# Shared down product one group later, a new order of the parts in a step, and expert weights loaded seven experts ahead

**Profile.** One profiled execution on the slowest core, in us unless ns is written; L12 is line 12 of the kernel. 1 busy time (PEld: TensorE's weight loads), 2 busy tenths in 40 slices (PEclk: granted clock), 3 DMA queues, 4 the chain that ended last, 5 costly groups with the idle time before them and its releaser, 6 DMA issues.

```text
span 990.4 us, 25326 instructions
## 1 busy us (share of the span) xinstructions
PE 854.4 (86%) x5295; PEld 741.9 (75%) x5296; DVE 590.2 (60%) x1909; ACT 561.5 (57%) x1449; POOL 560.1 (57%) x445
## 2 busy tenths in 40 slices
PE   1688888878888866589999999999999989879994
PEld 1577777767777755478888888888888867768883
DVE  2588879868888755245555555555555544335552
ACT  2798978877887641235555555555555544425552
POOL 3127776774776665346656656666665545526564
PEclk9989999998999887699999999999999998989997
DMA  8466676654556335766666677766666887877573
GB/s 276 171 222 230 231 257 224 240 210 170 205 203 218 125 112 168 203 152 107 104 107 107 104 164 120 161 108 106 104 109 106 198 224 168 206 245 115 97 107 41
DMA packets 90253, 161.47 MB, mean 163 GB/s; under 512 B 11872, under 2 KB 76000, under 8 KB 86624
## 3 DMA queue, kind: packets, MB, share of 16 engines
q0 software_dynamic: 41728, 63.04, 34.4%
q1 hardware_dynamic: 47616, 97.09, 30.7%
q10 hardware_dynamic: 864, 0.84, 0.4%
HBM read 73.51 MB, written 87.41 MB: 162 GB/s over the span
## 4 chain that ended last, share of the span: by engine, by line
PE 57%; DMA 14%; DVE 9%; ACT 8%; issue 7%; SPq 3%; POOL 1%; POOLq 0%; DVEq 0%; ACTq 0%
PE bank L1187 16%; PE bank L1188 15%; PE bank L1189 15%; DMA ring<-split_w 6%; PE bank L1243 4%; PE bank L1273 4%; DMA ring<-in_weights 3%; DVE sxl L951 2%; DVE shl L963 2%; DMA xl<-lists 2%; ACT ring L629 1%; ACT ring L637 1%; PE bank L1161 1%; DMA out<-ysb,dest 1%; POOL lists L536 1%
## 5 line engine op out<-in xcount | busy, mean ns | idle before, releaser
L570 POOL DMA_INDIRECT out<-ysb,dest x208 | 323.6, 1556 | 257.4 <-ACT ysb L735 183.2
L536 POOL DMA_INDIRECT lists<-ring,pos x192 | 200.8, 1046 | 125.7 <-DVE pos L945 66.4
L1059 DVE TENSOR_TENSOR xTl<-bank,xTh 128x256 fp32r<-128x256 f32 x208 | 88.4, 425 | 195.1 <-ACT xTh L719 173.5
L724 ACT ACTIVATE hTh<-bank 128x256 fp32r<-128x256 f32 x208 | 79.8, 384 | 215.2 <-PE bank L1273 214.3
L1187 PE MATMUL bank<-ring,xTh 128*128 x416 | 187.1, 450 | 5.4 <-DVE xTl L1059 4.6
L1188 PE MATMUL bank<-ring,xTh 128*128 x416 | 168.2, 404 | 0.0
L1189 PE MATMUL bank<-ring,xTl 128*128 x416 | 167.9, 404 | 0.0
L1065 DVE TENSOR_TENSOR hTl<-bank,hTh 128x256 fp32r<-128x256 f32 x208 | 88.4, 425 | 85.7 <-ACT hTh L724 85.2
L1187 PE MATMUL bank<-ring,hTh 128*128 x416 | 135.0, 325 | 0.3 <-DVE hTl L1065 0.3
L719 ACT ACTIVATE xTh<-bank 128x256 fp32r<-128x256 f32 x208 | 79.9, 384 | 90.4 <-PE bank L1243 90.3
L1189 PE MATMUL bank<-ring,hTl 128*128 x416 | 117.5, 283 | 0.0
(11 more groups left out here) (148 smaller groups left out, 1694.3 us busy)
## 6 DMA issues: line engine op xcount, KB each, us to landing
xl<-lists SPq DMA_DIRECT2D x208, 136.5 KB, 2.1
split_w<-ring SPq DMA_DIRECT2D x14, 1536.0 KB, 5.9
ring<-split_w SPq DMA_DIRECT2D x14, 1536.0 KB, 6.6
ring<-in_weights SPq DMA_DIRECT2D x17, 768.0 KB, 7.9
X<-in_x POOLq DMA_DIRECT2D x16, 512.0 KB, 7.6
out<-X SPq DMA_DIRECT2D x16, 512.0 KB, 6.0
out<-ysb,dest POOLq DMA_INDIRECT x208, 3.9
lists<-ring,pos POOLq DMA_INDIRECT x192
```

The lines of the kernel that those rows point to most:

```text
L536: nc.gpsimd.indirect_dma_start(out=lists, out_offset=bass.IndirectOffsetOnAxis(ap=pos[p][:, i:i + 1], axis=0), in_=x2[p][:, j, :], in_offs ...
L570: nc.gpsimd.indirect_dma_start(out=rows, out_offset=bass.IndirectOffsetOnAxis(ap=dest[u][:, 0:1], axis=0), in_=ysb[u][:], in_offset=None, ...
L724: nc.scalar.activation(hTh[:, u % 2].rearrange("p k t -> p (k t)"), p_hT[u % 2][:, 0:FF], ACT.Copy).then_inc(s_hh, 1)
L1059: nc.vector.tensor_tensor(xTl[:, u % 2].rearrange("p k t -> p (k t)"), p_xT[u % 2][:, 0:D], xTh[:, u % 2].rearrange("p k t -> p (k t)").bi ...
```

**Starting point.**

| what | before |
|---|---|
| median of 3 runs | 996.52 us |
| the profiled execution's own time | 992.49 us |
| its span in the trace | 990.4 us |
| TensorE matmul busy | 854.4 us (86%) |
| VectorE busy | 590.2 us (60%) |
| ScalarE busy | 561.5 us (57%) |
| GpSimd busy | 560.1 us (57%) |
| share of TensorE in the chain that ended last | 57% |
| share of DMA in that chain | 14% |

**Task.**

```python
x = x + _L0_gnn_ref(_layernorm(x), adj, W, a)
x = x + _L0_ffn_ref(_layernorm(x), gate_w, expert_bias, ...)
# _L0_gnn_ref
h = einsum('bnf,fo->bno', X, W)                      # 256 -> 128
e = leaky_relu(h @ a[0] + swapaxes(h @ a[1], 1, 2), 0.2) + NEG * (1 - adj)
out = concatenate([softmax(e) @ h, h], axis=-1)
# _L0_ffn_ref, on 8192 tokens
shared_out = swiglu(xf @ shared_gate_up.T) @ shared_down.T
affinity = sigmoid(xf @ gate_w.T)
_, sel = top_k(affinity + expert_bias, 3)
gating = sel_aff / (sel_aff.sum(-1) + 1e-9)
hidden = swiglu(einsum('td,efd->tef', xf, expert_gate_up))   # 256 -> 256, of the chosen experts
out = shared_out + sum over k of gating * (hidden @ expert_down.T)
```

**Patch.** The shared down product and its addition and store move from lag -1 to lag -2, and TensorE does the down product early in a step. ScalarE, VectorE and TensorE run their parts in another order (the norm of the first layer moves on ScalarE from lag 3 to 4, the slope from lag 3 at the end of a step to lag 2 at its start). The ring is loaded seven experts ahead in place of three: after the first five list tiles SyncE issues the loads of experts 2 to 7 at once, then goes on with the list tiles, and a later load is looked at five slots behind. A slot's wait for weights is read from a new row of the table; slots of experts 2 to 7 wait for all six loads.

```diff
-VALUES = 5
+VALUES = 6
 AHEAD = 5
 BUFS = 8
...
-LATE = 1
 KEPT = 2
-PREFETCH = 3
+PREFETCH = RING - 1
+BEHIND = 5
...
-        def late_groups(eng, body):
-
-            for n in range(GROUPS, GROUPS + LATE):
-                body(n, n % 4, n // 4)
+        def first_late(eng, body):
+
+            body(GROUPS, 0, GROUPS // 4)
+
+        def second_late(eng, body):
+
+            body(GROUPS + 1, 1, GROUPS // 4)
...
-            stages(sp, (2, expert_weights), (-1, store_group))
+            stages(sp, (2, expert_weights), (-2, store_group))
...
             def next_expert(m):
                 first = sp.value_load(table[0:1, 2, bass.ds(m, 1)], min_val=0, max_val=1)
-                done = m - PREFETCH if isinstance(m, int) else sp.to_reg(m - PREFETCH)
                 with sp.If(first == 1):
                     e = sp.value_load(table[0:1, 0, bass.ds(m, 1)], min_val=0, max_val=E - 1 - PREFETCH)
 
-                    if not (isinstance(m, int) and m <= PREFETCH):
-                        sp.wait_ge(s_const, 16 * CONSTS)
-                        sp.wait_ge(s_dn, done)
+                    sp.wait_ge(s_dn, m)
                     sp.wait_ge(s_w, 16 * (e + PREFETCH))
                     sp.dma_start(ring[:, bass.ds((e + PREFETCH) % RING, 1)].squeeze(1).bitcast(F32),
                                  split_w[bass.ds(e + (PREFETCH - KEPT), 1)].squeeze(0)).then_inc(s_w, 16)
...
             for m in range(AHEAD):
                 load_tile(m, m)
-            stages(sp, (-1, store_group), groups=late_groups)
-            for e in range(KEPT, PREFETCH):
+            stages(sp, (-2, store_group), groups=first_late)
+            stages(sp, (-2, store_group), groups=second_late)
+            for e in range(KEPT, RING):
                 sp.dma_start(ring[:, e].bitcast(F32), split_w[e - KEPT]).then_inc(s_w, 16)
 
             def step_b(j, u, r):
                 if listed(j, AHEAD):
                     load_tile(j + AHEAD, (u + AHEAD) % 8)
-                if listed(j, 0):
-                    next_expert(j)
+                if listed(j, -BEHIND):
+                    next_expert(j - BEHIND)
 
             each_tile(sp, step_b)
+            for m in range(SLOTS + DRAIN - BEHIND, SLOTS):
+                next_expert(m)
...
-            stages(act, (0, copy_x2T), (-1, shared_silu), (3, norm1), (0, exp_logits), (2, exp_scores), (3, copy_xnT),
-                   (4, guess), (1, guess_last), (2, split_next), (-1, high0), (2, copy_probT), (-1, high1), (3, copy_h),
-                   (1, norm2), (0, rows_high), (3, split_shared), (3, slope), by_four=(norm2,))
-            stages(act, (-1, shared_silu), (-1, high0), (-1, high1), groups=late_groups)
+            stages(act, (2, slope), (0, copy_x2T), (2, exp_scores), (2, split_next), (0, exp_logits), (-1, shared_silu),
+                   (3, copy_xnT), (4, guess), (1, guess_last), (2, copy_probT), (0, rows_high), (1, norm2), (-1, high0),
+                   (-1, high1), (3, copy_h), (4, norm1), (3, split_shared), by_four=(norm2,))
+            stages(act, (-1, shared_silu), (-1, high0), (-1, high1), groups=first_late)
...
-            stages(dve, (1, add_graph0), (2, attention0), (1, add_graph1), (2, attention1), (1, add_graph2), (4, stats1_0),
-                   (1, add_graph3), (-1, gated0), (4, stats1_1), (0, route0), (4, deviation), (1, deviation_last),
-                   (0, route1), (-1, gated1), (0, route2), (0, route3), (4, newton0), (1, newton0_last), (0, route4),
+            stages(dve, (1, add_graph0), (1, add_graph1), (2, attention0), (2, attention1), (-2, sum0), (4, stats1_0),
+                   (-2, sum1), (1, add_graph2), (4, stats1_1), (1, add_graph3), (4, deviation), (1, deviation_last),
+                   (0, route0), (0, route1), (0, route2), (0, route3), (4, newton0), (1, newton0_last), (0, route4),
                    (4, newton1), (1, newton1_last), (0, route6), (4, newton2), (1, newton2_last), (0, route7),
-                   (4, newton3), (1, newton3_last), (-1, low0), (0, route8), (0, route9), (0, route10), (-1, low1),
-                   (2, split_next), (3, split_shared), (-1, sum0), (0, route11), (-1, sum1), (0, rows_low), (0, positions0),
-                   (0, route12), (0, positions1), (0, positions2), by_four=(stats1_0, route10, route12, positions2))
+                   (4, newton3), (1, newton3_last), (0, route8), (-1, gated0), (0, route9), (0, route10), (-1, gated1),
+                   (2, split_next), (0, route11), (0, route12), (3, split_shared), (-1, low0), (-1, low1),
+                   (0, rows_low), (0, positions0), (0, positions1), (0, positions2),
+                   by_four=(stats1_0, route10, route12, positions2))
...
+            nc.vector.tensor_scalar(ej[:, 7], ej[:, 0], 1.0, None, ALU.is_ge)
+            nc.vector.tensor_scalar(tv[:, 5], ej[:, 0], float(KEPT), float(16 * RING), ALU.is_ge, ALU.mult)
+            nc.vector.tensor_scalar(ej2[:, 0], ej[:, 0], 1.0, 16.0, ALU.add, ALU.mult)
             nc.vector.tensor_scalar(tv[:, 0], ej[:, 0], float(E - 1), None, ALU.min).then_inc(s_tb, 1)
             dve.wait_ge(s_tb, 9)
             nc.vector.scalar_tensor_tensor(ej[:, 5], ej[:, 2], float(P), ej[:, 4], ALU.mult, ALU.add)
             nc.vector.tensor_copy(tv[:, 4], ej[:, 3])
-            nc.vector.tensor_tensor(tv[:, 2], ej[:, 3], ej[:, 6], ALU.mult).then_inc(s_tb, 1)
+            nc.vector.tensor_tensor(ej2[:, 2], ej[:, 7], ej[:, 6], ALU.mult)
+            nc.vector.tensor_tensor(ej2[:, 1], ej2[:, 0], tv[:, 5], ALU.max).then_inc(s_tb, 1)
             dve.wait_ge(s_tb, 10)
+            nc.vector.tensor_tensor(tv[:, 2], ej2[:, 2], ej[:, 3], ALU.mult)
+            nc.vector.tensor_scalar(tv[:, 5], ej2[:, 1], float(16 * KEPT), float(16 * E), ALU.max, ALU.min)
             nc.vector.tensor_scalar(tv[:, 1], ej[:, 5], float(E * REGION), None, ALU.min).then_inc(s_tb, 1)
-            stages(dve, (-1, gated0), (-1, gated1), (-1, low0), (-1, low1), groups=late_groups)
+            stages(dve, (-2, sum0), (-2, sum1), (-1, gated0), (-1, gated1), (-1, low0), (-1, low1),
+                   groups=first_late)
...
-            nc.vector.tensor_copy(table[:, 4], bank[2][0:1, 0:2 * P]).then_inc(s_rows, 1)
-            stages(dve, (-1, sum0), (-1, sum1), groups=late_groups)
+            nc.vector.tensor_copy(table[:, 4:6].rearrange("p v j -> p (v j)"), bank[2][0:1, :]).then_inc(s_rows, 1)
+            stages(dve, (-2, sum0), (-2, sum1), groups=second_late)
...
             def weights_in(j, u):
 
                 dve.reg_load(experts[u % 4], table[0:1, 0, bass.ds(j + 0, 1)])
-                e = dve.value_load(table[0:1, 0, bass.ds(j + 0, 1)], min_val=0, max_val=E - 1)
-                dve.wait_ge(s_w, 16 * (e + 1))
+                loaded = dve.value_load(table[0:1, 5, bass.ds(j + 0, 1)], min_val=16 * KEPT, max_val=16 * E)
+                dve.wait_ge(s_w, loaded)
...
-            stages(pe, (0, transpose_x2), (-1, shared_gate), (0, logits), (-1, shared_up), (3, transpose_xn1),
-                   (2, transpose_prob), (3, project), (2, attend), (-1, shared_down), (0, ranks), (3, score_sums),
+            stages(pe, (0, transpose_x2), (-2, shared_down), (0, logits), (-1, shared_gate), (3, transpose_xn1),
+                   (2, transpose_prob), (-1, shared_up), (3, project), (2, attend), (0, ranks), (3, score_sums),
                    by_four=(transpose_x2,))
...
-            stages(pe, (-1, shared_gate), (-1, shared_up), groups=late_groups)
+            stages(pe, (-2, shared_down), (-1, shared_gate), (-1, shared_up), groups=first_late)
...
-            stages(pe, (-1, shared_down), groups=late_groups)
+            stages(pe, (-2, shared_down), groups=second_late)
```

More of the change, by code:

```diff
@@ L204, in build @@
         ej = sb("ej", [P, 8, 2], F32)
+        ej2 = sb("ej2", [P, 3, 2], F32)
         tv = sb("tv", [P, VALUES, 2], F32)
```

**After the run.** Run time went up by 3.5%.

Forecast was 984 us. The changed kernel takes 1,027.3 us (median of 4 runs, 1,026.4 to 1,031.8) and the kernel before 993.4 us (4 runs); the ratio is 1.035, with a 95% interval of 1.030 to 1.041. It is slower by 34 us. The profiled execution has a span of 1,029.5 us, 39.1 us more than that of before.

What follows compares the result with a forecast made beforehand. In the first stage no engine is full and hand-overs set the time; in the expert stage, ring loads delay work. 996.5 - 13 (new order) - 16.3 (late loads) + 17 (stage start) is 984 us, range 964 to 1,004 us.

Steps and rivals of the forecast that it cites:

- the whole new order: First stage, 60 to 380 us: most of TensorE's 22.4 us wait for shl goes, part returns as another wait; 13 us credited.
- The late down product: First stage: with the down product one group later, shl is long ready, so most of TensorE's 22.4 us wait goes.
- The late bursts of ring loads: Late expert stage, 800 to 848 and 848 to 896 us: matmuls missing worth 9.8 and 16.3 us; 16.3 us credited.
- the second burst: Expert stage, 848 to 896 us: 103 matmuls missing; the last loads fall away with seven experts ahead, gaining 16.3 us.
- the first burst: Expert stage, 800 to 848 us: 62 matmuls missing, 9.8 us; still three loads in a row, so nothing credited.
- The start of the second stage: Start of expert stage: six ring loads hold tile 5 about 33 us, 21 us idle for 4; 17 us charged.
- The net of the ring: Expert stage: 17 us charged at its start against 16.3 us credited late in it.
- The other side: Six loads hold tile 5 for 40 us or more, TensorE's clock lower, first stage trades waits: 1,008 us; slower by over 1%: 0.16.

**Why the prediction was wrong.**

**The main cause of the 34 us.** The change moved ScalarE's split of the next expert's weights from behind the norm's guess to near the start of its step. The raw weights have one staging buffer, so load (8.4 us), ScalarE's split, the ScalarE and VectorE work that follows it in program order, VectorE's low split and SyncE's two stores form a closed loop of 23.0 us, longer than the 20.9 us step of before. ScalarE's waits for that load, between 60 and 380 us, went from 1.5 to 28.6 us, and the step went to 23.1 us. With the split alone put back behind the guess the kernel took 998.3 us in place of 1,027.3; with every engine's order kept and only the load issued ahead of the two stores it took 1,002.1 us. So the loop made 25 to 29 of the 34 us.

**The step that failed** is "I credit 13 us for the whole new order" of the first stage. It priced the new order by TensorE's waits for shl (22.4 us) and sxl (9.7 us) alone and took the rest of three reordered lists as neutral. The first stage ended 38.7 us later instead of 13 us earlier. The waits for shl did go away as foretold. What was missed is that a part moved forward in an in-order list also moves forward its wait, here for a DMA that in most steps had landed before its use, and puts everything behind it, the guess, the copy of h, behind that DMA. The old trace had the warning: a load issued at 210.47 us was first read at 226.49 us, 16.0 us later, and such a load took 9.4 us to land (median), so the slack was, as an estimate from the two, 6.6 us. ScalarE's list alone could use that up, and VectorE's list, which says when the buffer comes free, was changed as well.

**The late down product.** The prediction said that it takes the wait for shl off TensorE's path, and it did. With the split of the weights behind the guess, the kernel takes 998.3 us with the product late and 1,071.9 us with it back at the old lag. But those 74 us are a need of the new order, which makes the low halves late on VectorE (TensorE then waited 5.1 us a step for shl, and the step was 5.2 us longer); they are no gain over the kernel before. The new order without the loop is still 7 us slower than the kernel before (ratio 1.007). What the late product is worth with the old order was not run.

**The late bursts of ring loads** were credited with 16.3 us. At the full rate 48 us hold 304 matmuls. The two late windows lacked 62 and 103 before; after, one lacks 82 and the stretch behind it is full. That is 83 fewer, 13.1 us. The mechanism was right, the last loads no longer stand in the second burst, and the size slightly too large: the first burst, credited with nothing, lacks 87 matmuls where it lacked 70 (80 us around the whole burst).

**The start of the second stage** was charged 17 us for a list tile behind six ring loads. The first 48 us of the stage hold 129 matmuls for 225, which is 15.2 us; TensorE waited 18.3 us for the sixth tile where it had waited 3.9 us. Right. The tile issued at 453.99 us, behind loads issued from 449.3 us, landed 22.7 us later. The Trainium skill, "DMA: Bandwidth & Descriptors", section "Queues, rings and completion order", says that each DMA engine consumes descriptors in the order of the ring, and that SyncE's queue has one ring on each engine; the trace agrees, both here and in the load of raw weights that landed in 8.4 us behind two stores and in 5.8 us ahead of them.

**The net of the ring**, 17 less 16.3 us, was forecast as 0.7 us. The second stage lasted 585.7 us for 585.3, and the ring's part alone on the kernel before took 990.1 us beside 991.4. Right.

**The other side** was named as the full hold of the six loads plus a first stage that trades one wait for another, 1,008 us. A first stage that gets slower was not considered at all, and the range ended at 1,004 us. Some 7 us, and what sets the step of 21.2 us once the loop is cut, stay open: two waits of TensorE that looked like the cause (39.7 us for the copy of h, then 27.4 us for shl) changed places when the copy of h was moved ahead on ScalarE, and that kernel took 999.4 us. The traces leave two candidates, neither tested. With the loop cut TensorE is busy 17.5 us a step for 17.2 us before, at a lower clock, and VectorE 17.4 us for 16.6 us, with the same operations: its low halves shl took 1.04 us in place of 0.69 us each and its low split 2.16 in place of 1.75 us, more than the subtraction for sxl gave back (1.21 in place of 1.74 us). Where VectorE and GpSimd meet in a step had changed.

**What to carry to other kernels.**

Before moving a part forward in an in-order engine's list, find every buffer that it shares with other engines, write down the loop that returns the buffer (load, use, second use, stores ahead in the queue, next load), and compare its length with the step; with a single buffer the step cannot be shorter than this loop, and a list of waits does not show how much slack is left in it (it showed 1.5 us before). Moving a DMA's issue ahead of stores that nobody waits for is a cheap cut: it touches no compute engine's order. And an engine's long wait in such a pipeline is a symptom until a run that removes it gets faster.

**What the runs showed of the hardware.**

VectorE and GpSimd hold each other up in these traces. In the kernel before, a 128x8 operation of VectorE took as long as the GpSimd addition beside it:

```profile
227.83 1.19 POOL L545 TENSOR_TENSOR X<-X,ring 128x512 f32 x1
227.86 1.19 DVE L824 SCALAR_TENSOR_TENSOR nw<-nw 128x8 f32<-128x8 f32 x1 [0.18 <-issue]
```

and with the split put back in the changed kernel it went both ways within one step:

```profile
285.44 1.75 DVE L780 TENSOR_TENSOR ring<-ring 128x1536 fp32r<-128x1536 f32 x1
...
286.12 2.11 POOL L549 TENSOR_TENSOR X<-X,ring 128x512 f32 x1
...
287.31 1.00 DVE L933 TENSOR_TENSOR ring<-aff,den 128x64 f32<-128x64 f32 x1
```

The same GpSimd addition took 2.11 us, to 288.23, where VectorE's low split ran until 287.19; then VectorE's 128x64 product, 0.22 us elsewhere, ended only at 288.31. Which VectorE operation pays depends on the order: between 60 and 380 us the 128x1024 subtraction for sxl took 1.74 us on average before and 1.22 us after. The Trainium skill, "SBUF — State Buffer", section "SBUF: two separate sides", says that a VectorE operation with two SBUF inputs and a GpSimd operation that reads SBUF take one port pair in turn, each for its whole length; these rows agree.

TensorE's clock was lower in the new order of the first stage. From 60 to 380 us the granted clock was 0.94 before and 0.95 with the ring's part alone, but 0.89 in the changed kernel and 0.88 with ScalarE's split put back behind the guess, where TensorE was busy as long as before (263.6 us for 1,713 recorded matmuls, before 263.8 us for 1,750). In the changed kernel the same eight score sums took 1.92 us in one step, behind a wait of 2.4 us, and 1.05 us in the next, behind a wait of 3.3 us; the first is about the lower of the two levels, 1.2 GHz, the second the full 2.4 GHz. So the length of the one wait ahead does not decide it. Nor did taking that wait away bring the clock back: with the copy of h moved ahead the median matmul of the score sums fell from 0.42 to 0.28 us, and the clock of the whole stretch was still 0.88. Which pattern of waits costs the clock was not isolated. It may be part of the 7 us that stay open.
